# Two-layer graph attention: layer-0 results turned by VectorE block transposes and a DRAM bounce

## What was changed

For the 26 graphs 3 to 28, the layer-0 result is no longer turned by TensorE. VectorE transposes 32x32 blocks of `x_mid` into `blocks` (one instruction, three slots after the item), SyncE stores that to DRAM and loads it back in another order into `xt_mid`, and ScalarE and GpSimd make `xt_hi` and `xt_lo` from there with rearranged views. The other six graphs stay on TensorE. Also: `normal` goes from GpSimd (one instruction) to ScalarE (two), the addition of beta and the store come one slot later, `neg_mean` is computed in two instructions of one column instead of one of two, and `make_mask` of a layer-0 item moves from the end of the slot ahead into the item's own slot.

```diff
--- before.py
+++ after.py
@@ -44,8 +44,9 @@
 class Item:
 
 
-    def __init__(self, layer, n, b, n2, n4, b4, round, mask):
+    def __init__(self, layer, n, b, n2, n4, b4, round, mask, turned, b2, due):
         self.layer, self.n, self.b = layer, n, b
+        self.turned, self.b2, self.due = turned, b2, due
         self.n2, self.n4, self.b4, self.round = n2, n4, b4, round
         self.mask = mask
 
@@ -66,14 +67,17 @@
     ORDER = item_order(B)
     ITEMS = len(ORDER)
     POS = {pair: k for k, pair in enumerate(ORDER)}
-    FIRST, BODY = 9, 8
+    FIRST, BODY = 10, 8
     TURNS = (ITEMS - FIRST - 9) // BODY
 
     assert all(ORDER[k + BODY * t] == (ORDER[k][0], ORDER[k][1] + BODY // 2 * t)
-               for k in range(FIRST - 2, FIRST + BODY + 2) for t in range(TURNS))
+               for k in range(FIRST - 4, FIRST + BODY + 2) for t in range(TURNS))
 
     SPARE, SPARE_MASK = (0, B - 5), 4
     DRAIN = 2
+    QUADS, QUAD = 4, 32
+    TURNED = range(3, B - 3)
+    UNTURNED = [k for k, (layer, b) in enumerate(ORDER) if layer == 1 and b not in TURNED]
     SCALE = -1.0 / float(D) ** 0.5
     ROOT_D = float(D) ** 0.5
 
@@ -83,7 +87,9 @@
             return None
         layer, b = ORDER[k]
         return Item(layer, n=turn * BODY + k, b=turn * (BODY // 2) + b, n2=k % 2, n4=k % 4, b4=b % 4,
-                    round=turn + b // 4, mask=SPARE_MASK if b in SPARE and isinstance(turn, int) else b % 4)
+                    round=turn + b // 4, mask=SPARE_MASK if b in SPARE and isinstance(turn, int) else b % 4,
+                    turned=b in TURNED, b2=(b - TURNED.start) % 2,
+                    due=turn * (BODY // 4 * DMA) + ((b - TURNED.start) // 2 + 1) * DMA)
 
     def wait_items(eng, sem, it, lag=0):
 
@@ -132,6 +138,11 @@
         mask = [sb(f"mask{i}", [P, LC, L], BF16) for i in range(5)]
         x_mid = [sb(f"x_mid{i}", [P, LC, D]) for i in range(4)]
         x_out = sb("x_out", [P, LC, D])
+        blocks = [sb(f"blocks{i}", [P, QUADS, P]) for i in range(2)]
+        xt_mid = [sb(f"xt_mid{i}", [P, QUADS, P]) for i in range(2)]
+        bounce = [nc.dram_tensor(f"bounce{i}", [QUADS, QUAD, QUADS, P], F32, kind="Internal").ap() for i in range(2)]
+        bounce_in = [t.rearrange("a i b e -> (a i) b e") for t in bounce]
+        bounce_out = [t.rearrange("a i b e -> (i b) a e") for t in bounce]
 
         xt_hi = [sb(f"xt_hi{i}", [P, DC, L], F32R) for i in range(4)]
         xt_lo = [sb(f"xt_lo{i}", [P, DC, L], F32R) for i in range(4)]
@@ -171,6 +182,9 @@
         x_loaded = [sem(f"x_loaded{i}") for i in range(4)]
         adj_loaded = [sem(f"adj_loaded{i}") for i in range(4)]
         stored = sem("stored")
+        bounced = [sem(f"bounced{i}") for i in range(2)]
+        turned_loaded = [sem(f"turned_loaded{i}") for i in range(2)]
+        blocks_done = sem("blocks_done")
 
         ident_zero, ident_done, consts_done, gamma_done = (
             sem(n) for n in ("ident_zero", "ident_done", "consts_done", "gamma_done"))
@@ -196,6 +210,14 @@
         xt_rows = x_t.rearrange("b (c p) l -> b p c l", p=P)
         adj_rows = adj.rearrange("b (c p) m -> b p c m", p=P)
         out_rows = out.rearrange("b (c p) d -> b p c d", p=P)
+
+        def by_block(tile):
+
+            return tile[:].rearrange("p f (c a j) -> p c f a j", c=LC, a=QUADS, j=QUAD)
+
+        def of_blocks(tile):
+
+            return tile[:].rearrange("p a (c f j) -> p c f a j", c=LC, f=DC, j=QUAD)
 
         def h_bank(k):
 
@@ -262,9 +284,16 @@
                     load(x_in[old.b4], x_rows[old.b + 4], x_loaded[old.b4])
                     sp.wait_ge(mask_done, old.b + 1)
                     load(adj_in[old.b4], adj_rows[old.b + 4], adj_loaded[old.b4])
-                if old is not None and old.layer == 1 and k - 2 < ITEMS - 2:
-                    sp.wait_ge(out_done, old.b + 1)
-                    sp.dma_start(out_rows[old.b], x_out[:]).then_inc(stored, DMA)
+                mid = item(k - 3, turn)
+                if mid is not None and mid.layer == 0 and mid.turned:
+                    sp.wait_ge(blocks_done, mid.b - (TURNED.start - 1))
+                    sp.dma_start(bounce_in[mid.b2], blocks[mid.b2][:]).then_inc(bounced[mid.b2], DMA)
+                if mid is not None and mid.layer == 1 and k - 3 < ITEMS - 2:
+                    sp.wait_ge(out_done, mid.b + 1)
+                    sp.dma_start(out_rows[mid.b], x_out[:]).then_inc(stored, DMA)
+                if mid is not None and mid.layer == 0 and mid.turned:
+                    sp.wait_ge(bounced[mid.b2], mid.due)
+                    sp.dma_start(xt_mid[mid.b2][:], bounce_out[mid.b2]).then_inc(turned_loaded[mid.b2], DMA)
 
             run_slots(sp, slot)
 
@@ -355,7 +384,7 @@
                     transpose4(ps_pt, prob).then_inc(pt_psum, 1)
                 if k == 3:
                     combine_weights(1, 1)
-                if later is not None and later.layer == 1:
+                if later is not None and later.layer == 1 and not later.turned:
                     if k + 2 == POS[1, 0]:
                         pe.wait_ge(w_lo_done, 4)
                     pe.wait_ge(mid_done, later.b + 1)
@@ -398,8 +427,13 @@
             def high_half_of_x(it):
 
                 wait_items(act, sv_psum[1], it, lag=4)
+                if it.layer == 1 and it.turned:
+                    act.wait_ge(turned_loaded[it.b2], it.due)
+                    nc.scalar.activation(by_block(xt_hi[it.n4]), of_blocks(xt_mid[it.b2]),
+                                         ACT.Copy).then_inc(xt_hi_done, 1)
+                    return
                 if it.layer == 1:
-                    act.wait_ge(xt_psum, it.b + 1)
+                    act.wait_ge(xt_psum, it.b + 1 if it.b < TURNED.start else it.b + 1 - len(TURNED))
                     src = ps_xt
                 else:
                     act.wait_ge(xt_loaded[it.b4], it.round * DMA + DMA)
@@ -410,7 +444,7 @@
                 high_half(it, h_psum, hc_hi[it.layer][it.n2][:, :, 0, :], h_bank(k)[:], h_hi_done)
 
             def slot(k, turn):
-                it, before, after, later, old = (item(k + d, turn) for d in (0, -1, 1, 2, -2))
+                it, before, after, later, old, added = (item(k + d, turn) for d in (0, -1, 1, 2, -2, -4))
                 if later is not None and later.layer == 0:
                     high_half_of_x(later)
                 if after is not None:
@@ -446,6 +480,16 @@
                             last.then_inc(prob_done, 1)
                         last = nc.scalar.activation(v_hi[it.n2][:, c, :], ps_sv[it.n2][:, c, 1, :], ACT.Copy)
                     last.then_inc(v_hi_done, 1)
+                if old is not None and k - 2 < ITEMS - 2:
+
+                    wait_items(act, rstd_done, old)
+                    wait_items(act, centred_done, old)
+                    if k >= 4:
+                        act.wait_ge(mid_done if added.layer == 0 else out_done, added.b + 1)
+                    for c in range(LC):
+                        last = nc.scalar.activation(normal[old.n2][:, c, :], centred[old.n2][:, c, :], ACT.Identity,
+                                                    scale=rstd[old.n2][:, c:c + 1])
+                    last.then_inc(normal_done, 1)
 
             high_half_of_x(item(0, 0))
             high_half_of_x(item(1, 0))
@@ -549,8 +593,10 @@
                                                               ALU.mult, ALU.add, accum_out=y_sum[old.n2][:, c:c + 1])
                     last.then_inc(y_done, 1)
                     wait_items(dve, y_done, old)
-                    nc.vector.tensor_scalar(neg_mean[old.n2][:], y_sum[old.n2][:], -1.0 / D, None,
-                                            ALU.mult).then_inc(mean_done, 1)
+                    for c in range(LC):
+                        last = nc.vector.tensor_scalar(neg_mean[old.n2][:, c:c + 1], y_sum[old.n2][:, c:c + 1],
+                                                       -1.0 / D, None, ALU.mult)
+                    last.then_inc(mean_done, 1)
                 if after is not None:
                     low_half_of_h(after, k + 1)
                 if k == 0:
@@ -559,8 +605,11 @@
                     low_half_of_pt(before)
                 if old is not None and urgent(k - 2):
                     centre(old, k - 2)
+                if it is not None and it.layer == 0 and k > 0:
+                    make_mask(it)
                 mask_scores(it, before, 0)
-                if later is not None and later.layer == 1:
+                if later is not None and later.layer == 1 and not later.turned:
+                    wait_items(dve, xt_lo_done, later, lag=1)
                     low_half(later, xt_hi_done, xt_lo[later.n4][:], ps_xt[:], xt_hi[later.n4][:], xt_lo_done)
                 mask_scores(it, before, 1)
                 if old is not None and not urgent(k - 2):
@@ -576,8 +625,14 @@
                     copy_c(1)
                 if it is not None:
```

(52 more changed lines are left out.)

## What the kernel has to compute

```python
def layer(x, adj, Wq, Wk, Wv, Wo, bo, gamma, beta):      # x [32, 256, 256], adj [32, 256, 256]
    Q, K, V = x @ Wq, x @ Wk, x @ Wv
    sc = einsum('bld,bmd->blm', Q, K) / 16
    sc = where(adj == 0, -inf, sc)                       # rows without a neighbour: all 0
    out = einsum('blm,bmd->bld', softmax(sc, -1), V)
    y = x + out @ Wo + bo
    mu, var = mean(y, -1), mean((y - mu) ** 2, -1)
    return (y - mu) * rsqrt(var + 1e-5) * gamma + beta
x = layer(layer(x, adj, *L0), adj, *L1)
```

## Baseline

| | |
|---|---|
| time, median of 3 (lowest to highest) | 428.52 us (428.39 to 428.91) |
| span of the profiled execution | 426.7 us |
| TensorE (PE) busy | 415.1 us, 97% |
| VectorE (DVE) busy | 373.6 us, 88% |
| GpSimd (POOL) busy | 329.0 us, 77% |
| ScalarE (ACT) busy | 283.4 us, 66% |
| chain that ended last, shares | PE 93%, DVE 2%, ACT 1%, DMA 1%, issue 1% |
| chain, lines of TensorE | ps_sv 41%, ps_h 21%, ps_o 21%, ps_pt 7%, ps_xt 3% |
| DMA | 36.73 MB, mean 86 GB/s |

### One profiled run, no edit

One profiled execution on the slowest core, in us unless ns is written; L12 is line 12 of the kernel. 1 busy time (PEld: TensorE's weight loads), 2 busy tenths in 40 slices (PEclk: granted clock), 3 DMA queues, 4 the chain that ended last, 5 costly groups with the idle time before them and its releaser, 6 DMA issues.

```text
span 426.7 us, 9187 instructions
## 1 busy us (share of the span) xinstructions
PE 415.1 (97%) x2730; PEld 379.2 (89%) x2730; DVE 373.6 (88%) x1100; ACT 283.4 (66%) x839; POOL 329.0 (77%) x356
## 2 busy tenths in 40 slices
PE   7999999999999999999999999999999999999991
PEld 5898999999999999999999999999999999999981
DVE  0679999998999989999999998999998899898886
ACT  3566677676677666667667666776776766676662
POOL 2546788789778788878778987777897887977584
PEclk9999999999999999999999999999999999999999
DMA  8942300333321232332123332122332212000012
GB/s 253 332 154 84 116 2 29 97 101 99 99 73 54 72 98 98 98 98 56 56 85 98 98 98 89 37 70 98 98 98 98 86 50 66 26 25 26 1 51 74
DMA packets 37912, 36.73 MB, mean 86 GB/s; under 512 B 2304, under 2 KB 37888, under 8 KB 37888
## 3 DMA queue, kind: packets, MB, share of 16 engines
q1 hardware_dynamic: 37888, 36.45, 27.4%
HBM read 28.05 MB, written 8.39 MB: 85 GB/s over the span
## 4 chain that ended last, share of the span: by engine, by line
PE 93%; DVE 2%; ACT 1%; DMA 1%; issue 1%; SPq 1%; POOLq 0%; DVEq 0%; POOL 0%; ACTq 0%
PE ps_sv L343 41%; PE ps_h L295 21%; PE ps_o L295 21%; PE ps_pt L284 7%; PE ps_xt L284 3%; DMA xt_in<-in_x_t_dram 1%; DVE y L547 1%; SPq L214 1%; ACT square L426 0%; PE ps_sv L309 0%; DVE neg_mean L552 0%; PE ps_xt L309 0%; ACT prob L442 0%; PE ps_xt L295 0%; POOLq L104 0%
## 5 line engine op out<-in xcount | busy, mean ns | idle before, releaser
L640 POOL TENSOR_TENSOR normal<-centred,rstd 128x512 f32<-128x512 f32 x62 | 64.5, 1040 | 54.8 <-DVE centred L505 52.3
L343 PE MATMUL ps_sv<-hc_hi,xt_lo 128*128 128x512 f32 x256 | 105.4, 412 | 0.1
L343 PE MATMUL ps_sv<-hc_hi,xt_hi 128*128 128x512 f32 x256 | 100.4, 392 | 0.0
L343 PE MATMUL ps_sv<-hc_lo,xt_hi 128*128 128x512 f32 x256 | 100.1, 391 | 0.0
L442 ACT ACTIVATE prob<-ps_sv,neg_max 128x256 f32<-128x256 f32 x128 | 60.9, 476 | 46.6 <-DVE neg_max L531 44.8
L396 ACT ACTIVATE hc_hi<-ps_h 128x512 fp32r<-128x512 f32 x63 | 37.7, 598 | 73.9 <-PE ps_h L295 73.9
L295 PE MATMUL ps_h<-xt_hi,a_lo 128*128 128x256 f32 x252 | 71.4, 283 | 0.7 <-DVE a_lo L466 0.7
L295 PE MATMUL ps_h<-xt_lo,a_hi 128*128 128x256 f32 x252 | 71.3, 283 | 0.0
L295 PE MATMUL ps_o<-v_hi,pt_hi 128*128 128x256 f32 x252 | 71.3, 283 | 0.0
L295 PE MATMUL ps_h<-xt_hi,a_hi 128*128 128x256 f32 x252 | 71.3, 283 | 0.0
L295 PE MATMUL ps_o<-v_lo,pt_hi 128*128 128x256 f32 x252 | 71.3, 283 | 0.0
(11 more groups left out here) (73 smaller groups left out, 1004.2 us busy)
## 6 DMA issues: line engine op xcount, KB each, us to landing
xt_in<-in_x_t_dram SPq DMA_DIRECT2D x32, 256.0 KB, 2.9
adj_in<-in_adj_dram SPq DMA_DIRECT2D x32, 256.0 KB, 3.6
x_in<-in_x_dram SPq DMA_DIRECT2D x32, 256.0 KB, 3.2
out_dram<-x_out SPq DMA_DIRECT2D x30, 256.0 KB, 2.2
w_WqT<-in_L_WqT_dram SPq DMA_DIRECT2D x2, 256.0 KB, 4.4
w_WkT<-in_L_WkT_dram SPq DMA_DIRECT2D x2, 256.0 KB, 4.9
w_WvT<-in_L_WvT_dram SPq DMA_DIRECT2D x2, 256.0 KB, 5.5
w_Wo<-in_L_Wo_dram SPq DMA_DIRECT2D x2, 256.0 KB, 6.2
```

The costliest lines, as they stand in the source:

```text
L343: last = nc.tensor.matmul(ps_sv[it.n2][:, c, :, :], u[:, f, rows], w[:, f, :, :], start=(i == 0), stop=(i == len(terms) - 1))
L640: nc.gpsimd.tensor_tensor(z[:], centred[old.n2][:], rstd[old.n2][:].unsqueeze(2).to_broadcast([P, LC, D]), ALU.mult).then_inc(normal_done, 1)
```

## On the chip

Change in run time: +2.8%.

The changed kernel takes 440.19 us (439.61 to 441.28), against 428.45 us before on the same chip: ratio 1.0278, 95% interval 1.0260 to 1.0296. It is 11.7 us slower, where 10.5 us less was forecast.

What follows compares the result with a forecast made beforehand. TensorE was taken to bound the kernel: 428.5 us less 26 x 0.44 = 11.4 us gives 417.1 us, plus 1 us for the start, later last store and order stalls: 418.0 us, range 416.3 to 423.0.

Steps and rivals of the forecast that it cites:

- The saving on TensorE: On TensorE's path: 26 of the 32 groups of x_mid transposes go, 0.44 us each, 11.4 us in all.
- VectorE fits: VectorE's work per pair of slots: it needs 10.7 to 11.7 us and fits in TensorE's 12.12 us.
- neg_mean: On VectorE: its 0.642 us for two elements a partition is mostly waiting beside GpSimd; split halves may avoid it.
- my rival for the other side: On VectorE: block transpose takes 3 us, limit about 13.2 us a pair, about 445 us; chance of slower 0.08.
- ScalarE and GpSimd have room: ScalarE gains 124 passes of about 0.375 us, near 80% busy; GpSimd loses 64.5 us, gains 26 x 1.3 us.
- The bounce fits: DRAM store and load take about 2.2 + 3.2 us of about 8 us before xt_hi, 2 to 3 us spare.

## Looking back

### Why the prediction was wrong

**The main cause.** Moving `normal` from GpSimd to ScalarE took away a wait that kept GpSimd still while VectorE ran `centred`. In every second slot GpSimd had stood idle for about 1.7 us there (52.3 us in 30 waits), in the other only passes over two elements ran beside `centred`. GpSimd now runs passes of 1.3 us over SBUF beside it (x_bias in layer-0 slots, and in layer-1 slots the xt_lo that the change gave it), and the two instructions of `centred` take 1.9 us a slot in place of 0.88 (110.2 us in all, before 56.1). With the whole change kept and only a wait added that starts x_bias after centred, the kernel took 423.69 us in place of 440.19. With centred reading one of its two tiles from PSUM in the loop, and no wait or order changed, it took 422.61 us. The kernel before with nothing but normal moved and beta one slot later took 441.49 us, and 430.30 us once x_bias waited for centred; a part of that came from `neg_mean`, which has two columns there and met GpSimd's passes too. The kernel before took 428.3 to 428.5 us.

**The saving on TensorE: right.** I took 0.44 us a pair off a path of 12.56 us. With centred reading PSUM in the loop the pair took 12.14 us, all TensorE. Over the whole kernel I forecast 26 times 0.44, or 11.4 us, and only a part came back: that run took 422.61 us, 5.8 less than before. Six of the 26 groups of transposes lie outside the loop, where `centred` was still held, and moving `normal` costs some 2 us by itself; how the 5.6 us that are missing divide was not measured.

**VectorE fits: wrong, and this is the step that failed.** I summed its durations from the old trace, 10.7 to 11.7 us a pair, and took `centred` at what it measured there, 0.88 us a slot. That duration held for a GpSimd that waited. The two held passes add 2.1 us a pair, and the pair came to 12.99 us; VectorE was busy 315.9 us of the 320 between 60 and 380 us. The rest of the sum was sound: in the run with centred partly from PSUM, VectorE is busy 286.5 us of the 320 between 60 and 380 us, or 10.9 us a pair of 12.14.

**neg_mean: right.** I expected its 0.642 us to be mostly a wait beside GpSimd, which two one-column instructions may not have. They take 0.149 us each. The wait is seen in the kernel before: all 61 instances above 0.25 us end within 0.04 us of the end of a GpSimd pass of over 1 us. I saw that GpSimd can hold VectorE in one operation and did not ask which others the change would bring beside it.

**The block transpose: my rival for the other side was the wrong one.** I named a transpose of 3 us, with which VectorE becomes the limit at 13.2 us a pair and 445 us; it took 1.14 us, at the upper end of what I had summed. It is not what cost the time: cut to a quarter in the loop, the kernel took 440.22 us. That these 13.2 and 445 us came near the measured 12.99 and 440.19 us is luck: it put at VectorE what belongs there, but by an operation that was not the cause.

**ScalarE and GpSimd have room: right as shares, wrong as a reading.** ScalarE is busy 73%, where I had said near 80%, and GpSimd 69%; a pass of `normal` took 0.506 us, where I took 0.375. But `normal` in ScalarE's queue waits for GpSimd's rstd, up to 1.3 us in 26 slots (30.9 us), and holds back xt_hi and hc_hi behind it. So, as the traces read, ScalarE and GpSimd became a ring as long as VectorE's own row of work: from one xt_lo to the next 12.98 us when the transpose was cut. Of the two held `centred` of a pair only the one in the layer-0 slot lies on both ways round, and with x_bias kept off it the pair fell to 12.27 us.

**The bounce fits: right.** Store 2.0 us, load 2.8 us. In the kernel after a load issued at 206.7 us is read by xt_hi at 213.3 us, so it lies ready for some 3.8 us.

The Trainium skill has this rule, in "SBUF — State Buffer", section "SBUF: two separate sides": VectorE and GpSimd share a pair of ports under an exclusive lock, which a VectorE instruction takes in a two-port mode "or with two SBUF inputs (only against a GpSimd op that reads SBUF)", and the later one fully blocks. The trace agrees on which instructions are held: centred with two SBUF tiles took 1.9 us for its two instructions in place of 0.88, and with one from PSUM none of 80 was above 482 ns; the block transpose, with one input, was never above 1.160 us. The two instructions lengthened by 0.2 us less than they lay beside the pass: 1.11 of 1.28 us and 1.04 of 1.25 in the changed kernel, 0.61 of 0.81 with x_bias held back. On who comes first it is less clear: the trace has centred start at 200.98 us, 0.02 us before xt_lo, and centred is the one that was held.

What stays open: about 2 us of the cost of moving `normal`, most of it in the last slots (430.30 against 428.3 us with the meetings gone). And the whole change with `normal` left on GpSimd was not run, so it is not shown what the meetings with xt_lo would cost then.

### What to carry to other kernels

A wait can protect as well as cost: before work is moved off GpSimd, list what it waited for, and which VectorE instructions with two SBUF inputs its next passes will now fall on. A duration in a trace holds for the neighbours that it had there. And when two branches of a loop end within 0.1 us of each other, a saving on one of them is worth nothing (0.7 us a pair here), so look for the piece that lies on both.

### What the runs showed of the hardware

- `centred`, 128x256 float32 with two SBUF inputs: 0.48 us alone, while one instance that meets a GpSimd pass of 1.3 us over SBUF takes up to 1.6 us. With one input from PSUM: 0.48 us in all 80.
- A tensor_scalar over 128x2 of SBUF took 0.642 us in the mean beside a busy GpSimd and ended together with GpSimd's pass (204.38 + 0.97 = 205.35 us, x_mid until 205.31); over 128x1 it took 0.149 us, never above 0.156, with such passes beside it.
- A 32x32 block transpose of float32 on VectorE took 1.14 us for 128x512 with strides on its input, and 0.40 us for 128x128; for 128x512 that is 0.45 us more than a subtraction (0.69 us).
